# GpSimd's queue in a fused attention and expert layer: scatter of block 0 ahead of gather 3, the turn given ahead of each gather, the early ranks behind the last normalisation

## The chip, the cores and the metric

The kernel runs on one core of a Trainium2 chip. The metric is device time in microseconds, the median of several executions. The engines are TensorE (PE), VectorE (DVE), ScalarE (ACT), GpSimd (POOL) and SyncE (SP); "POOLq" in a row is POOL's instruction queue.

## What is computed

The reference is one transformer layer on 2 x 1024 tokens of width 256, all in float32:

```python
x = x + gated_linear_attention(layernorm(x))    # chunks of 128 tokens, 8 heads
h = layernorm(x)
w = top_p(softmax(h @ router_w.T), 0.9)         # 8 experts, ranks by probability
for e in range(8):
    out += (silu(h @ gate_w[e].T) * (h @ up_w[e].T)) @ down_w[e].T * w[:, e:e + 1]
x = x + out
```

Top-p keeps, for each token, the likeliest experts until their sum passes 0.9. For that, each expert needs the sum of the probabilities ranked before it (ties go by index).

## The kernel before

**Attention.** Eight chunk steps, each for both batch rows. The last two (`NCH-2` and `NCH-1`) also end in the normalised rows `x2n` and `v`, which `normalise2` (L804, DVE) writes and which SP stores to the DRAM tensor `token_rows`. `S["x2n_d"]` counts those writes (two a chunk, 16 in all), `S["mean2_d"]` counts the negated means (L794, one a chunk, 8 in all).

**Routing.** Tokens are ranked in two parts. For the first ("early") part, of 10 of the 16 token tiles, DVE compares (L744), and POOL does three elementwise operations of 128 x 640: one at L334, and a pair at L349 and L351, which count `S["rank_d"]` up to 5. DVE then waits for `rank_d` 5 and reduces (L762), writes `keep` (L764) and `wts` (L765), and copies the router's logits (L808), which PE waits for before the next router product.

**Expert blocks.** The kept tokens of each expert are packed in blocks of 256 tokens (two tiles of 128), at least three blocks an expert. Blocks run in one sequence, 0 to last. For each block b:

- DVE copies the block's indices to `idx_g` (`next_gather`, L841), POOL gathers 2 x 128 rows from DRAM into `xg` with two indirect DMAs (`gather(b)`, L339), DVE copies them to `xcur` (`take`, L846), PE transposes (L1309), ACT and DVE split into `xhi` and `xlo` (L596, L851).
- PE does gate and up products (L1286 to L1288) in two halves, ACT the SiLU (L602), DVE the product `hid` (L871), ACT its high part `hhi` (L609), DVE its low part `hlo` (L876), PE the down products into the bank `pVY` (L1322 to L1324).
- In `sum_out(b + 1)` ACT copies the block's output indices to `idx_s` (L615) and scales `pVY` into `ybuf` (L619, two operations), which counts `S["y_tile_d"]`. PE waits for `y_tile_d` j before it opens block j's sum in `pVY`.
- POOL adds `ybuf` to the output in DRAM with two indirect DMAs (`scatter(b)`, L368). `S["scattered"]` counts 32 a block when they have landed.

There is one `idx_s` and one `ybuf`, so ACT waits for a turn: `sum_out(j)` begins with `e.wait_ge(S["scatter_turn"], j)`. Turn 1 is given behind gather 1, and every later turn b + 1 by `scatter(b)`, once scatter b - 1 has landed.

**POOL's order.** Everything on POOL runs in the order of its program: gather 0, the rank pair, gather 1, gather 2, gather 3, scatter 0, and then a loop over b from 1 of gather b + 3 and scatter b. In block 2, ACT, PE and DVE run in program order too: DVE takes gather 3 (`take(3)`) and writes `idx_g` for gather 4 before it computes `hid` of block 2; ACT runs `sum_out(2)` behind `hhi` of block 2's first half.

Of the kernel before, what the change touches and what calls it, by code (L numbers as in the profile page):

```python
# [5 lines left out]
def gla_moe_layer(nc, x, Wq, Wk, Wkg1, Wkg2, bkg2, Wv, Wg, bg, Wo, rw, gate_w, up_w, down_w, out):  # L6
# [19 lines left out]
    NB, T, D = 2, 1024, 256  # L26
    NCH = T // P
# [31 lines left out]
    with ExitStack() as ctx:  # L59
# [3 lines left out]
        def sem(name):  # L63
            return ctx.enter_context(nc.semaphore(name))
# [105 lines left out]
        S = {name: sem(name) for name in names.split()}  # L170
# [114 lines left out]
        def _(e):  # L285
# [49 lines left out]
            def gather(b):  # L335
                e.wait_ge(S["idx_g_d"], b + 1)
                e.sem_inc(S["turn_pool"], 1)
                for u in range(2):
                    e.indirect_dma_start(out=xg[:, u, :], out_offset=None, in_=rows[:, :],  # L339
                                         in_offset=bass.IndirectOffsetOnAxis(ap=idx_g[:, u:u + 1], axis=0)).then_inc(S["gathered"], 16)  # L340
# [4 lines left out]
            e.wait_ge(S["xn_st"], 16 * early.stop // NB)  # L345
            gather(0)
            e.wait_ge(S["rank_d"], 3)
            e.wait_ge(S["mean2_d"], NCH)
            e.tensor_tensor(ranks_before[:, early], ranks_before[:, early], ties[:, early], ALU.add).then_inc(S["rank_d"], 1)  # L349
            e.wait_ge(S["rank_d"], 4)  # L350
            e.tensor_tensor(ranks_before[:, early], ranks_before[:, early], other, ALU.mult).then_inc(S["rank_d"], 1)  # L351
# [5 lines left out]
            e.wait_ge(S["xn_st"], 16 * NCH)  # L357


            def scatter(b, first=False):  # L360
                if not first:
                    e.wait_ge(S["scattered"], 32 * b)
                    e.sem_inc(S["scatter_turn"], 1)
                e.wait_ge(S["idx_s_d"], b + 1)
                e.wait_ge(S["y_tile_d"], b + 1)
                e.sem_inc(S["turn_pool"], 1)
                for u in range(2):
                    e.indirect_dma_start(out=sums[:, :], out_offset=bass.IndirectOffsetOnAxis(ap=idx_s[:, u:u + 1], axis=0),  # L368
                                         in_=ybuf[:, u * D:(u + 1) * D], in_offset=None, compute_op=ALU.add,
                                         bounds_check=TOK - 1, oob_is_err=False).then_inc(S["scattered"], 16)  # L370

            gather(2)
            gather(3)
            scatter(0, first=True)
            e.wait_ge(S["starts_d"], 1)
            last_block = e.value_load(starts[0:1, E + 1:E + 2], min_val=MINB * E - 1, max_val=MAXB * E - 1)
            with e.Fori(1, last_block) as b:
                gather(b + AHEAD)
                scatter(b)
            for u in range(2):  # L380
# [1334 lines left out]
```

## Time and profile before

| | |
|---|---|
| median of 3 executions | 400.72 us (400.56 to 401.11) |
| the profiled execution's own time | 401.95 us |
| its span, first to last instruction | 399.8 us |
| PE busy | 374.4 us, 94% of the span |
| DVE, ACT, POOL busy | 274.2, 206.5, 149.7 us |
| mean granted TensorE clock | 0.98 |
| PE's share of the chain that ended last | 83% |

All times of instructions are microseconds from the start of the span. The span is 2.15 us shorter than the profiled execution's own time, which in turn is 1.2 us above the median; differences between two kernels' spans are read as differences of their times. The three executions lie 0.55 us apart.

### The profile page before, as it was taken

How to read it: one execution, taken by the hardware profiler on the slowest of the kernel's cores; microseconds unless marked ns; L12 is line 12 of the kernel's file. 1: busy time of each engine (PE TensorE's matmuls, PEld its weight loads, DVE VectorE, ACT ScalarE, POOL GpSimd, SP SyncE). 2: the span in 40 equal slices, each digit the busy share in tenths (PEclk: the TensorE clock that was granted, in tenths of full speed). 3: DMA queues.
4: the chain of work that ended last, by engine and by line, in shares of the span. 5: the costliest groups of instructions: out<-in, count | busy, mean ns of one | idle time of the engine just before them, and what ended most of it. 6: DMA issues, size and time to landing. Idle time of an engine off the chain costs nothing.

```text
span 399.8 us, 9072 instructions
## 1 busy us (share of the span) xinstructions
PE 374.4 (94%) x3230; PEld 340.2 (85%) x3231; DVE 274.2 (69%) x610; ACT 206.5 (52%) x436; POOL 149.7 (37%) x139
## 2 busy tenths in 40 slices
PE   6999999999999899859999999999999999999990
PEld 6767777787786789759999999999999999999980
DVE  4799888898798879744776756844684774574430
ACT  3765787787665442234635445444654634643340
POOL 4000000000001512375665665655565564765553
PEclk9999999999999999988999999999999999999995
DMA  5911012310420231042383282383047355343342
GB/s 179 355 39 55 2 57 83 123 53 26 142 94 7 81 84 31 18 69 46 53 218 61 47 224 48 55 225 61 20 71 206 49 130 136 48 64 59 48 63 22
DMA packets 31277, 34.51 MB, mean 86 GB/s; under 512 B 7302, under 2 KB 25424, under 8 KB 31248
## 3 DMA queue, kind: packets, MB, share of 16 engines
q0 software_dynamic: 9792, 13.12, 19.6%
q1 hardware_dynamic: 19472, 19.93, 15.0%
q10 hardware_dynamic: 1984, 1.08, 0.9%
q8 instruction: 17, 0.28, 0.3%
q14 instruction: 12, 0.10, 0.1%
HBM read 23.06 MB, written 11.80 MB: 87 GB/s over the span
## 4 chain that ended last, share of the span: by engine, by line
PE 83%; DVE 5%; issue 4%; ACT 3%; POOL 2%; POOLq 1%; DVEq 0%; ACTq 0%
PE pS L1286 7%; PE pVY L1322 6%; PE pS L1287 6%; PE pS L1288 6%; PE pQG L1286 5%; PE pQG L1287 5%; PE pVY L1324 5%; PE pQG L1288 5%; PE pVY L1323 5%; PE pS L1374 4%; PE pVY L1235 3%; PE pX L1309 2%; PE pQG L1240 2%; PE pO L1442 2%; PE pX L1477 2%
## 5 line engine op out<-in xcount | busy, mean ns | idle before, releaser
L368 POOL DMA_INDIRECT out_dram<-ybuf,idx_s x48 | 80.6, 1680 | 61.0 <-ACT ybuf L619 49.7
L339 POOL DMA_INDIRECT xg<-token_rows,idx_g x54 | 56.7, 1049 | 61.9 <-DVE idx_g L841 41.2
L1322 PE MATMUL pVY<-whi,hhi 128*128 128x256 f32 x192 | 57.2, 298 | 4.2 <-ACT ybuf L619 4.2
L1286 PE MATMUL pS<-xhi,whi 128*128 128x256 f32 x192 | 57.1, 298 | 1.2 <-DVE xlo L851 0.8
L609 ACT ACTIVATE hhi<-masked 128x512 fp32r<-128x512 f32 x49 | 30.9, 630 | 50.6 <-DVE masked L871 49.2
L1287 PE MATMUL pS<-xlo,whi 128*128 128x256 f32 x192 | 54.7, 285 | 0.0
L1288 PE MATMUL pS<-xhi,wlo 128*128 128x256 f32 x192 | 54.6, 284 | 0.0
L1323 PE MATMUL pVY<-wlo,hhi 128*128 128x256 f32 x192 | 54.6, 284 | 0.0
L1324 PE MATMUL pVY<-whi,hlo 128*128 128x256 f32 x192 | 54.6, 284 | 0.0
L1286 PE MATMUL pQG<-xhi,whi 128*128 128x256 f32 x188 | 53.0, 282 | 0.0
L1287 PE MATMUL pQG<-xlo,whi 128*128 128x256 f32 x188 | 52.9, 282 | 0.0
L1288 PE MATMUL pQG<-xhi,wlo 128*128 128x256 f32 x188 | 52.8, 281 | 0.0
L876 DVE TENSOR_TENSOR hlo<-masked,hhi 128x512 fp32r<-128x512 f32 x49 | 33.7, 689 | 18.0 <-ACT hhi L609 17.6
L334 POOL TENSOR_TENSOR ties<-ties,earlier 128x640 f32<-128x640 f32 x1 | 1.5, 1546 | 116.5 <-DVE ties L744 116.5
L1286 PEld LDWEIGHTS pS<-xhi,whi 128*128 128x128 f32 x192 | 37.0, 192 | 5.3 <-DVE xlo L851 4.9
L1322 PEld LDWEIGHTS pVY<-whi,hhi 128*128 128x128 f32 x192 | 36.7, 191 | 4.6 <-ACT ybuf L619 4.4
L1287 PEld LDWEIGHTS pS<-xlo,whi 128*128 128x128 f32 x192 | 37.0, 193 | 0.0
L1288 PEld LDWEIGHTS pS<-xhi,wlo 128*128 128x128 f32 x192 | 36.8, 192 | 0.0
L602 ACT ACTIVATE masked<-pS 128x512 f32<-128x512 f32 x25 | 15.0, 598 | 42.3 <-PE pS L1288 42.3
L1323 PEld LDWEIGHTS pVY<-wlo,hhi 128*128 128x128 f32 x192 | 36.8, 192 | 0.0
L1324 PEld LDWEIGHTS pVY<-whi,hlo 128*128 128x128 f32 x192 | 36.7, 191 | 0.0
L1288 PEld LDWEIGHTS pQG<-xhi,wlo 128*128 128x128 f32 x188 | 35.4, 188 | 0.0
(303 smaller groups left out, 923.9 us busy)
## 6 DMA issues: line engine op xcount, KB each, us to landing
raw<-in_L_ffn_gate_w_dram SPq DMA_DIRECT2D x8, 512.0 KB, 3.9
raw<-in_L_ffn_up_w_dram SPq DMA_DIRECT2D x8, 512.0 KB, 5.2
raw<-in_L_ffn_down_w_dram SPq DMA_DIRECT2D x8, 512.0 KB, 6.1
out_dram<-x SPq DMA_DIRECT2D x7, 256.0 KB, 2.1
token_rows<-x2n SPq DMA_DIRECT2D x7, 256.0 KB, 2.2
xs<-in_L_attn_x_dram SPq DMA_DIRECT2D x2, 768.0 KB, 7.2
token_rows<-zrow SPq DMA_DIRECT2D x7, 132.0 KB, 6.9
xg<-token_rows,idx_g POOLq DMA_INDIRECT x54, 2.9
```

The costliest lines, as they stand in the source:

```text
L339: e.indirect_dma_start(out=xg[:, u, :], out_offset=None, in_=rows[:, :], in_offset=bass.IndirectOffsetOnAxis(ap=idx_g[:, u:u + 1], axis=0) ...
L368: e.indirect_dma_start(out=sums[:, :], out_offset=bass.IndirectOffsetOnAxis(ap=idx_s[:, u:u + 1], axis=0), in_=ybuf[:, u * D:(u + 1) * D], ...
L602: e.activation(gact[h][:], pG[h], ACT.Silu).then_inc(S[f"gact_d{h}"], 1)
L609: e.activation(hhi[h][:], hid[h][:], ACT.Copy).then_inc(S[f"hhi_d{h}"], 1)
L876: e.tensor_tensor(hlo[h][:], hid[h][:], hhi[h][:].bitcast(F32), ALU.subtract).then_inc(S[f"hlo_d{h}"], 1)
L1286: e.matmul(out_c, whi[q][:, w], x_hi[:, x], start=(k == 0), stop=False)
L1287: e.matmul(out_c, whi[q][:, w], x_lo[:, x], start=False, stop=False)
L1288: last = e.matmul(out_c, wlo[q][:, w], x_hi[:, x], start=False, stop=(k == KD - 1))
L1322: e.matmul(y, hhi[h][:, x], whi[q][:, w], start=opens, stop=False, skip_group_check=True)
L1323: e.matmul(y, hhi[h][:, x], wlo[q][:, w], start=False, stop=False, skip_group_check=True)
L1324: last = e.matmul(y, hlo[h][:, x], whi[q][:, w], start=False, stop=ends, skip_group_check=True)
L1374: last = e.matmul(to[:, u, r], k_inv[rows_of, b, :], q_pair[rows_of, :, b, :], start=True, stop=True, skip_group_check=True)
```

## The change

GpSimd's program is put in another order in three places.

1. Scatter 0 stands between gather 2 and gather 3; before, it stood behind gather 3.
2. In the loop, the wait for the landing of scatter b - 1 and the increment of `scatter_turn` stand ahead of gather b + 3; before, they stood between gather b + 3 and scatter b.
3. The rank pair (L349, L351) waits for `x2n_d` 16, all normalised rows, where it waited for `mean2_d` 8, all means.

```diff
             e.wait_ge(S["rank_d"], 3)
-            e.wait_ge(S["mean2_d"], NCH)
+            e.wait_ge(S["x2n_d"], NB * NCH)
             e.tensor_tensor(ranks_before[:, early], ranks_before[:, early], ties[:, early], ALU.add).then_inc(S["rank_d"], 1)
...
-            def scatter(b, first=False):
-                if not first:
-                    e.wait_ge(S["scattered"], 32 * b)
-                    e.sem_inc(S["scatter_turn"], 1)
+            def scatter(b):
                 e.wait_ge(S["idx_s_d"], b + 1)
                 e.wait_ge(S["y_tile_d"], b + 1)
                 e.sem_inc(S["turn_pool"], 1)
...
             gather(2)
+            scatter(0)
             gather(3)
-            scatter(0, first=True)
             e.wait_ge(S["starts_d"], 1)
...
             with e.Fori(1, last_block) as b:
+                e.wait_ge(S["scattered"], 32 * b)
+                e.sem_inc(S["scatter_turn"], 1)
                 gather(b + AHEAD)
                 scatter(b)
```

No operation and no DMA is added or taken away.

## Rows read from the trace of the kernel before

**Rows 1.** Whom PE waited for, longest in total first: total us, times, longest us

```profile
PE pVY L1322 <- ACT ybuf L619: 4.2, 1, 4.2
```

**Rows 2.** The same view for ACT

```profile
ACT idx_s L615 <- POOLq L363: 1.9, 1, 1.9
```

**Rows 3.** Timeline of PE, 168 to 186 us: start, duration, line, idle before

```profile
176.65 0.58 PE L1322 MATMUL pVY<-whi,hhi 128*128 128x256 f32 x1 [4.17 <-ACT ybuf L619]
...
179.38 0.41 PE L1286 MATMUL pS<-xhi,whi 128*128 128x256 f32 x1
...
182.79 0.30 PE L1287 MATMUL pS<-xlo,whi 128*128 128x256 f32 x1
```

**Rows 4.** Timeline of POOL, 166 to 172 us

```profile
166.03 1.89 POOL L339 DMA_INDIRECT xg<-token_rows,idx_g  x1 [8.23 <-DVE idx_g L841]
...
169.69 1.63 POOL L368 DMA_INDIRECT out_dram<-ybuf,idx_s  x1 [0.31 <-issue]
171.63 1.58 POOL L368 DMA_INDIRECT out_dram<-ybuf,idx_s  x1 [0.30 <-issue]
```

**Rows 5.** Timeline of ACT, 137 to 177 us

```profile
137.26 0.20 ACT L429 ACTIVATE rstd<-log_var 128x2 f32<-128x2 f32 x1
...
160.36 0.84 ACT L619 ACTIVATE ybuf<-pVY,wtile 128x256 f32<-128x256 f32 x2 [2.09 <-PE pVY L1324]
...
173.18 0.63 ACT L609 ACTIVATE hhi<-masked 128x512 fp32r<-128x512 f32 x1 [6.36 <-DVE masked L871]
...
175.77 0.82 ACT L619 ACTIVATE ybuf<-pVY,wtile 128x256 f32<-128x256 f32 x2
```

**Rows 6.** Windows: busy PE, PEld, DVE, ACT, POOL, granted clock, DMA share, GB/s

```profile
135.00:140.00 5.00, 3.51 (x32) 3.35 (x32) 4.53 (x10) 2.41 (x11) 3.06 (x2) 1.00 0.42 129
...
200.00:388.00 188.00, 187.16 (x1603) 183.32 (x1603) 115.83 (x224) 89.55 (x176) 109.03 (x81) 1.00 0.45 97
...
175.80:176.00 0.20, 0.00 (x0) 0.00 (x0) 0.00 (x0) 0.20 (x2) 0.01 (x1) 0.99 0.18 64
...
176.00:176.20 0.20, 0.00 (x0) 0.00 (x0) 0.00 (x0) 0.20 (x2) 0.00 (x0) 0.50 0.01 0
```

**Rows 7.** Timeline of DVE, 171 to 178 us

```profile
171.33 0.44 DVE L846 COPY xcur<-xg 128x528 f32<-128x528 f32 x1 [2.76 <-DMA xg<-token_rows,idx_g]
...
173.85 0.69 DVE L876 TENSOR_TENSOR hlo<-masked,hhi 128x512 fp32r<-128x512 f32 x1 [0.76 <-ACT hhi L609]
...
177.76 0.68 DVE L851 TENSOR_TENSOR xlo<-pX,xhi 128x512 fp32r<-128x512 f32 x1
```

**Rows 8.** POOL's line 363, the increment of the turn, in one stretch of 5 us (23 such)

```profile
L363 POOLq EVENT_SEMAPHORE  x1: 17/17/17, 203.6 to 203.6; - x1
```

**Rows 9.** The page's costliest groups: busy us, mean ns of one, idle us before

```profile
L339 POOL DMA_INDIRECT xg<-token_rows,idx_g x54 | 56.7, 1049 | 61.9 <-DVE idx_g L841 41.2
```

**Rows 10.** Timeline of POOL and DVE, 206 to 210 us

```profile
206.16 1.62 POOL L368 DMA_INDIRECT out_dram<-ybuf,idx_s  x1 [2.00 <-ACT ybuf L619]
...
209.51 0.43 DVE L846 COPY xcur<-xg 128x528 f32<-128x528 f32 x1
```

**Rows 11.** DMA issues: count and median us from issue to landing

```profile
xg<-token_rows,idx_g POOLq DMA_INDIRECT x54, 2.9
```

**Rows 12.** DVE's line 804: duration in ns min/median/max, first and last start

```profile
L804 DVE TENSOR_SCALAR x2n<-x,negmean,rstd x2: 1556/1622/1687, 136.0 to 137.4; 128x256 f32<-128x256 f32 x2
L804 DVE TENSOR_SCALAR v<-xn,negmean,rstd x2: 402/402/403, 139.0 to 139.4; 128x256 f32<-128x256 f32 x2
```

**Rows 13.** Timeline of POOL and DVE, 137 to 142 us

```profile
137.43 1.53 POOL L351 TENSOR_TENSOR ranks_before<-ranks_before,probs 128x640 f32<-128x640 f32 x1
...
141.12 0.69 DVE L1033 TENSOR_TENSOR xnT_lo<-pO,xnT_hi 128x512 fp32r<-128x512 f32 x1 [0.33 <-ACT xnT_hi L537]
141.73 0.81 DVE L762 TENSOR_REDUCE before<-ranks_before 128x80 f32<-128x640 f32 x1
```

**Rows 14.** DVE's line 846, the takes, in the whole span, columns as in rows 12

```profile
L846 DVE COPY xcur<-xg x24: 427/428/580, 161.2 to 379.1; 128x528 f32<-128x528 f32 x24
```

## The prediction

> **What bounds the kernel now.** I read the waits of PE first: PE is busy for 94% of the span and makes up 83% of the chain that ended last, so only what makes PE idle or slow can change the time. From block 1 on it has one long wait, for ACT's `ybuf` [rows 1]. Then the waits of ACT, to see why `ybuf` was late: ACT waited 1.9 us for POOL's line 363, the turn [rows 2]. Third, the timelines around that place. PE stood still for 4.17 us, from 172.48 to 176.65 [rows 3]. POOL issued scatter 0's second DMA at 171.63 [rows 4]. ACT had ended `hhi` at 173.18 + 0.63 = 173.81 and could have gone on, but began `ybuf` at 175.77 and ended it at 176.59 [rows 5]. The turn needs scatter 0 to have landed; it came 1.9 us behind 173.81, at 175.7, so that landing took at most 4.1 us from the issue of the second DMA. Fourth, the granted clock: full up to 176.0, half from there [rows 6]. PE's matmuls run at the lower of its two levels (1.2 instead of 2.4 GHz) until about 182.79, where they get shorter, 0.30 against 0.41 us [rows 3]. So the same wait costs twice: 4.17 us of pause and then 6.1 us at half clock. Elsewhere PE idles too and keeps its clock: 1.5 of the 5 us from 135 on, at a clock of 1.00 [rows 6].
>
> **Part 1, scatter 0 ahead of gather 3.** Scatter 0 needs block 0's `ybuf`, ready at 160.36 + 0.84 = 161.20 [rows 5]. POOL stands idle there, for 8.23 us ahead of gather 3 at 166.03 [rows 4]. Moved, scatter 0 starts at about 161.4 and takes 1.63 + 0.31 + 1.58 = 3.5 us, so it is through at 164.9; if both DMAs are stretched as gather 3's first was (1.89 us against a mean of 1.05 [rows 4, 9]), at 166.6. Gather 3's start is set by DVE's `idx_g` and stays, or moves by 0.6 at the worst. Its landing sets `take(3)` at 171.33, for which DVE waited 2.76 us [rows 7]; behind it stand, in program order, `hid`, `hhi` and `hlo` of block 2. These don't move. What moves is the turn: the second DMA is issued at about 163.4, lands by 163.4 + 4.1 = 167.5, and the turn may then be given behind gather 3's issue, some 3.4 us behind 166.03. Both lie ahead of 173.8.
>
> So `sum_out(2)` starts when `hhi` ends. `ybuf` runs from 173.81 to 174.63, by its 0.82 us [rows 5]. PE's other condition, `hlo`, ends at 173.85 + 0.69 = 174.54 [rows 7]. PE restarts at 174.70 instead of 176.65: **1.95 us** less. A pause of 4.17 - 1.95 = 2.2 us is left; what is late next is gather 3.
>
> **The clock.** Pauses that sum to 1.5 us in 5 left the clock at 1.00; the one of 4.17 us lost it 3.5 us after PE stopped, 172.48 to 176.0 [rows 3, 6]. A pause of 2.2 us is nearer the first, and ends 1.3 us before the moment of the fall. I take it that the clock holds. Then the 28 matmuls between 176.65 and 182.79 (12 down products, 16 others), 6.14 us at half clock, take 28 x 0.117 + 0.1 = 3.4 us; 0.117 is 187.16 / 1603, PE's time for one at full clock [rows 6]. That gives 2.7 us. Part of it returns: the next block needs `xlo`, which ended at 177.76 + 0.68 = 178.44 [rows 7], 1.85 us behind `ybuf`. With `ybuf` at 174.63 it ends at 176.5, while PE is through with the down products at 174.70 + 0.1 + 12 x 0.117 = 176.2. A wait of 0.35 us is uncovered that lay hidden behind slow matmuls. Net **2.35 us**.
>
> **Part 2, turn and wait ahead of the gathers.** In the loop the turn comes no earlier in effect: ACT waited for it once [rows 2]. But gather b + 3 now waits until scatter b - 1 has landed. Worked for one block: line 363 ran at 203.6 [rows 8], which bounds that landing. Gather 7 would start at 203.8; its two DMAs take 2 x 1.05 + 0.3 = 2.4 us [rows 9], so it ends at 206.2 and scatter 4 starts some 0.1 us behind its 206.16 [rows 10]. Nothing waits for that: the next turn is due a round later. The gather's second DMA is issued at 205.2 and lands at 208.1 by the median of 2.9 us [rows 11]; DVE takes it at 209.51 [rows 10]. The margin is 1.4 us. A landing that is later than that holds DVE's `take`, and behind it the next `idx_g`, the weight splits and the next `hid`. Cost **0**, hidden by that margin; without it, what the landing exceeds it by, in each block.
>
> **Part 3, ranks wait for `x2n`.** DVE's two `x2n` operations took 1556 and 1687 ns beside POOL's rank pair, `v` took 402 ns an operation after it [rows 12]: each of the first was held until one of POOL's had ended. After the change they end at about 136.8; `v` starts when ACT's `rstd` is there, at 137.46 [rows 5], and ends at 138.2. POOL then starts at 138.4 and with two operations of 1.53 us [rows 13] ends at 141.5. The reduction L762 needs them; it started at 141.73 [rows 13]. So the `x2n` rows come up to 1.4 us earlier, and the rank chain gives nearly all of that back, since the router's next product waits behind L762, L764, L765 and L808 in DVE's order. Against it stands a new neighbourhood: the pair now lies beside DVE's small copies (`wcur`, `idx_g`, `wtile`) ahead of `xlo` (L1033). The trace shows no such copy beside such an operation. Bounds: if not held, L762 starts at 141.6, **-0.15 us**; if held as `x2n` was [rows 12], `wtile` waits for POOL's second operation, `xlo` starts at 141.65 instead of 141.12 [rows 13], and L762 is 0.53 us late. The copies are nearest to L804 in kind (one operand, from SBUF), so I take **+0.5 us**. DVE and PE both run from here to gather 3 with little slack, so the shift arrives there whole.
>
> The Trainium skill bears on this choice. "SBUF — State Buffer", section "Who interferes with whom", says that VectorE and GpSimd share a pair of ports, that the later of the two is blocked for the whole of the other's instruction, and that copies and `tensor_scalar` can take part while reductions on trn2 can't; the L804 rows agree. "VectorE: DVE Perf Modes", section "Mode 2×_2P", makes it hang on shape: operands in SBUF and an even outermost dimension. A two-element copy meets that. By these pages part 3 costs the 0.5; were they not to hold for so small a copy, it would give 0.15. They speak against this part of the change.
>
> **Sum.** -1.95 - 2.35 + 0 + 0.5 = -3.8 us. The profiled execution's own time of 401.95 would be 398.15, its span 396.0. Its 401.95 lies 1.2 us above the median; taken off the median of 400.72, the forecast is **396.9 us**. With part 3 at its other bound it is 396.3.
>
> **Rivals.**
> - *The clock falls all the same.* For it: no row shows a pause of 2.2 us, between one that left the clock and one that lost it. Then the 2.35 us are gone: -1.95 + 0.5, 399.3 us. 15%.
> - *Gather 3 comes later and eats the gain.* Scatter 0 now issues beside the DVE chain that leads to `idx_g`, and each may hold the other. Some 1.1 us are free between 164.9 and 166.03. Were gather 3 late by 1 us, so would the restart be, and the pause 3.2 us: -0.95 + 0.5, 400.3 us with the clock lost, 397.9 with it held. 8%.
> - *POOL's loop becomes the bound: slower.* A round is now one chain: 1.93 us from scatter to its second DMA, up to 4.1 for the landing, 2.4 for the gather, 0.5 for steps between, 8.9 us in all. The rounds of the kernel take (379.1 - 171.3) / 22 = 9.44 us [rows 14]. With one DMA a round stretched by 0.84 us, as in [rows 4], it would be 9.75: 22 x 0.3 = 6.8 us, 403.7 us. It decides from 9.44 + 3.8 / 22 = 9.6 us. For it: the stretched DMA. Against: the mean of 54 is 1.05 us [rows 9]. 7%.
> - *The head loses its clock.* Between 141 and 144 us PE now has pauses up to 1.5 us with small products between. Six microseconds at half clock would cost 2.7 again: 399.6 us. 5%.
> - *Nothing measurable changes*, because `sum_out(2)` is held by something the waits don't name: 400.7 us. 5%.
>
> **How the numbers follow.** The forecast has 60%, with a range of its own of 395.7 to 398.0. To leave out no more than 2 in 10, the range must take in both cases of a fallen clock: 395.7 to 399.8. Above lie the slow loop, the change without effect and part of the late gather. About 0.2%, 0.8 us, is what a measurement of this kernel can tell from no change. Faster by more: 60 + 15 + 5 + half of the late gather, 84%. Same: 6%. Slower: 10%, the loop and a late gather with a lost clock.
>
> **What would show it.** Right: PE's wait for `ybuf` near 2.2 us, ACT's wait for the turn gone, a clock of 1.00 from 170 to 190 us, scatter 0 at 161.4 to 165 us, gather 3 between 166.0 and 166.6, `x2n` at 0.4 us an operation, L762 at about 142.2. Wrong: a later gather 3, DVE waiting for `xg` in each round, POOL without a pause between gather and scatter, or half clock behind PE's pause.

## The result and the profile after

| | before | changed |
|---|---|---|
| median of the runs of this comparison, us | 400.92 (400.32 to 405.19, 10 runs) | 406.23 (402.22 to 408.45, 10 runs) |
| profiled execution, own time / span, us | 401.95 / 399.8 | 407.73 / 405.7 |
| mean granted clock of TensorE | 0.980 | 0.976 |

The ratio is 1.0091, with an interval of 1.0052 to 1.0131: the change makes the kernel slower. The ratios here and below leave out runs more than 1.5% above the fastest of their kernel and are not quotients of the medians; this one stands for 3.6 us (2.1 to 5.3), while the medians differ by 5.3 us. The forecast was 396.9 us with a range of 395.7 to 399.8: the time moved the other way and lies outside the range.

The profile of the kernel before is not its usual execution. Its mean granted clock is 0.980 and its own time 401.95 us. Of the 109 executions of that kernel that were timed beside the experiments, 78 have a mean clock of 0.987 or 0.988, and these took 399.95 to 401.72 us. Differences between spans are therefore larger here than differences between medians.

The new order of POOL moves every line behind it by a line or two: the gather is still L339, the scatter is L365 (was L368), the turn L376 (was L363), `ybuf` L618, `idx_g` L840, the take L845.

Where PE waited, after the change (total us, times, longest us; here and below, groups in between are left out at "..."):

```profile
PE pS L1285 <- DVE xlo L850: 4.0, 6, 1.0
...
PE pVY L1321 <- ACT ybuf L618: 2.7, 2, 2.2
...
PE pZ L1234 <- DVE logits L807: 1.3, 1, 1.3
```

The long wait for `ybuf` [rows 1] has shrunk from 4.17 to 2.21 us, as forecast. Two waits are new: the router's product waits for DVE's `logits`, and gate and up products wait for `xlo`, which comes from the takes. PE's wait of 1.49 us for `x2n` before the router's first product (`PE pX L1457 <- DVE x2n L804: 1.5, 1, 1.5` before) is gone: part of that pause has moved behind the next gate products. The same view for ACT and for POOL, of the changed kernel:

```profile
ACT idx_s L614 <- POOLq L376: 7.6, 9, 2.7
```

```profile
POOL xg L339 <- issue: 80.7, 45, 8.2
...
POOL out_dram L365 <- issue: 14.8, 46, 1.1
```

ACT waits for the turn 9 times instead of once [rows 2]. The idle time ahead of POOL's gathers now stands under "issue", which means that the view names nobody who ended it; the chain below shows that the landing of the scatter before it fills most of that time. For DVE's `idx_g`, their main wait before [rows 9], the gathers wait only 2 times. The scatter, which used to wait for `ybuf`, now follows the gather at once. The page's chain that ended last says the same. It was PE for 83% of the span and is now:

```profile
PE 52%; DMA 15%; issue 11%; POOL 6%; DVE 6%; ACT 4%; DVEq 1%; POOLq 1%; ACTq 1%; SPq 0%
DMA out_dram<-ybuf,idx_s 8%; POOL out_dram L365 4%; DMA xg<-token_rows,idx_g 4%; PE pS L1373 4%; PE pS L1285 3%; PE pVY L1234 3%; PE pS L1287 3%; PE pS L1286 3%; PE pVY L1321 3%; PE pVY L1323 2%; PE pQG L1285 2%; PE pVY L1322 2%; PE pQG L1286 2%; PE pQG L1287 2%; PE pQG L1239 2%
```

One round of that chain, in order of time (start, duration, what):

```profile
229.94 3.76 DMA out_dram<-ybuf,idx_s
...
233.73 0.02 POOLq L376
...
233.90 0.80 issue
234.71 0.32 POOL xg L339
```

And POOL's timeline over the same round (start, duration, idle before in brackets):

```profile
225.00 1.01 POOL L339 DMA_INDIRECT xg<-token_rows,idx_g  x1 [3.13 <-issue]
226.32 1.40 POOL L339 DMA_INDIRECT xg<-token_rows,idx_g  x1 [0.30 <-issue]
228.02 1.62 POOL L365 DMA_INDIRECT out_dram<-ybuf,idx_s  x1 [0.30 <-issue]
229.94 1.57 POOL L365 DMA_INDIRECT out_dram<-ybuf,idx_s  x1 [0.30 <-issue]
234.71 1.01 POOL L339 DMA_INDIRECT xg<-token_rows,idx_g  x1 [3.19 <-issue]
236.03 0.98 POOL L339 DMA_INDIRECT xg<-token_rows,idx_g  x1 [0.30 <-issue]
237.31 1.63 POOL L365 DMA_INDIRECT out_dram<-ybuf,idx_s  x1 [0.30 <-issue]
```

The reader can add up the round. From the first scatter DMA to the second: 229.94 - 228.02 = 1.92 us. Until it has landed: 3.76. Until the gather's first DMA starts: 234.71 - 233.70 = 1.01, of which 0.80 is the pause between the queue's release of the gather and its start. Until the next scatter: 237.31 - 234.71 = 2.60. Together 9.29 us, with nothing stretched. The round from gather to gather here is 9.71, since one gather DMA took 1.40 us instead of 0.98. One later round took 12.01 us (gathers at 253.93 and 265.94), because a scatter DMA and its landing were stretched:

```profile
258.87 6.08 DMA out_dram<-ybuf,idx_s
```

**Where the time arises.** PE restarts in block 2 at 178.19 us, against 176.65 before [rows 3]. I split the difference there.

- The changed trace runs 0.64 us late from the start (POOL's L334 starts at 122.70, before at 122.04).
- Gather 2 starts at 158.91, before at 155.41: 2.86 us later, once those 0.64 are off. The windows below show the clock in that stretch.
- The pause in block 2 is 1.95 us shorter. 0.64 + 2.86 - 1.95 = 1.55, the restart is 1.54 late.
- From the restart to the end: 405.7 - 178.19 = 227.5 us against 399.8 - 176.65 = 223.15, 4.4 us more. Up to the end of PE's last product (393.41 against 388.84) it is 3.0 us; that understates what the loop costs PE, since the stretch before holds 6.1 us at half clock and this one 2.9. The other 1.3 us lie behind PE's last product. The last block's scatter starts 2.54 us behind it (395.95), before 0.99 us (389.83): it stands in POOL's order behind the last round, whose gather waited for a landing although no block takes its rows.

Windows of the changed kernel (columns as in rows 6):

```profile
143.00:143.40 0.40, 0.00 (x0) 0.00 (x0) 0.37 (x4) 0.00 (x0) 0.31 (x1) 1.00 0.00 0
143.80:144.00 0.20, 0.20 (x2) 0.20 (x2) 0.00 (x0) 0.00 (x0) 0.20 (x1) 0.50 0.09 21
...
150.20:150.40 0.20, 0.20 (x3) 0.20 (x3) 0.20 (x1) 0.00 (x0) 0.00 (x0) 0.50 0.00 0
150.40:150.60 0.20, 0.20 (x3) 0.20 (x3) 0.17 (x2) 0.00 (x0) 0.00 (x0) 0.85 0.00 0
...
177.60:177.80 0.20, 0.00 (x0) 0.00 (x0) 0.20 (x1) 0.20 (x2) 0.20 (x1) 0.92 0.31 84
177.80:178.00 0.20, 0.00 (x0) 0.00 (x0) 0.20 (x1) 0.20 (x1) 0.20 (x1) 0.50 0.88 211
...
181.00:181.50 0.50, 0.50 (x5) 0.50 (x5) 0.29 (x2) 0.00 (x0) 0.41 (x1) 0.82 0.49 31
```

The clock fell in the head at about 143.6, at the end of PE's new pause for `logits` (1.25 us, up to 143.67), and stayed at its lower level until 150.4. It fell a second time at 177.8, inside the shortened pause of block 2, and came back in 181.0 to 181.5.

### The profile page after: what moved, and what is told of

It reads as the page before. It is cut to its first block, busy times and chain, and to the rows that moved or that the text cites. A ratio compares the mean times of both kernels' runs of the same rounds, so it can differ in the third digit from the quotient of the medians.

```text
span 405.7 us, 9072 instructions
## 1 busy us (share of the span) xinstructions
PE 377.2 (93%) x3230; PEld 342.7 (84%) x3231; DVE 274.4 (68%) x610; ACT 206.3 (51%) x436; POOL 150.9 (37%) x139
## 4 chain that ended last, share of the span: by engine, by line
PE 52%; DMA 15%; issue 11%; POOL 6%; DVE 6%; ACT 4%; DVEq 1%; POOLq 1%; ACTq 1%; SPq 0%
DMA out_dram<-ybuf,idx_s 8%; POOL out_dram L365 4%; DMA xg<-token_rows,idx_g 4%; PE pS L1373 4%; PE pS L1285 3%; PE pVY L1234 3%; PE pS L1287 3%; PE pS L1286 3%; PE pVY L1321 3%; PE pVY L1323 2%; PE pQG L1285 2%; PE pVY L1322 2%; PE pQG L1286 2%; PE pQG L1287 2%; PE pQG L1239 2%
## 5 line engine op out<-in xcount | busy, mean ns | idle before, releaser
L339 POOL DMA_INDIRECT xg<-token_rows,idx_g x54 | 57.5, 1065 | 106.2 <-issue 80.7
L365 POOL DMA_INDIRECT out_dram<-ybuf,idx_s x48 | 80.9, 1685 | 19.5 <-issue 14.8
L334 POOL TENSOR_TENSOR ties<-ties,earlier 128x640 f32<-128x640 f32 x1 | 1.5, 1544 | 117.2 <-DVE ties L743 117.2
L1285 PEld LDWEIGHTS pQG<-xhi,whi 128*128 128x128 f32 x188 | 35.4, 188 | 0.0
```

The lines of the kernel that those rows point to most:

```text
L1285: e.matmul(out_c, whi[q][:, w], x_hi[:, x], start=(k == 0), stop=False)
```

## The experiments

Twelve kernels, each timed in five rounds against the kernel before on the same chip. The first four take the change apart.

**1. Scatter 0 ahead of gather 3, nothing else.**

```
             gather(2)
-            gather(3)
             scatter(0, first=True)
+            gather(3)
```

> Scatter 0 ahead of gather 3, nothing else changed. Theory (three causes that add: a shorter pause in block 2, a head that loses its clock through the ranks' wait, and a POOL loop that has become one chain through the loop's order): this part is the good one. PE's pause in block 2 falls from 4.2 to 2.2 to 3.0 us (the turn still stands behind gather 4 in POOL's queue, so up to 0.8 us of the gain may be missing), nothing else moves, 1 to 4 us faster, depending on whether the clock survives the pause. Rival (moving scatter 0 is what hurts, by holding gather 3 and DVE's chain): gather 3 more than 0.5 us later in relation to idx_g, and no gain or a loss.

Measured: 398.21 us (397.32 to 403.54) against 400.89; ratio 0.9935, interval 0.9895 to 0.9976. Its span is 395.6, 4.2 us under the one before; the forecast's two terms for this part are 1.95 + 2.35 = 4.3. POOL's timeline of this kernel, then its windows, then two of DVE's takes:

```profile
162.18 1.63 POOL L368 DMA_INDIRECT out_dram<-ybuf,idx_s  x1 [4.36 <-ACT ybuf L619]
...
166.12 1.88 POOL L339 DMA_INDIRECT xg<-token_rows,idx_g  x1 [0.32 <-issue]
```

```profile
174.00:176.00 2.00, 1.14 (x9) 1.17 (x10) 1.69 (x5) 1.71 (x5) 1.29 (x2) 1.00 0.41 104
```

```profile
186.84 0.43 DVE L846 COPY xcur<-xg 128x528 f32<-128x528 f32 x1
...
375.00 0.43 DVE L846 COPY xcur<-xg 128x528 f32<-128x528 f32 x1
```

Gather 3 starts at 166.12, before at 166.03 [rows 4]: it was hardly moved, but it now starts right behind scatter 0, which was 0.8 us later than forecast (162.18 instead of 161.4). The clock holds through the pause, now 2.28 us. The gathers still wait for `idx_g` 18 times. PE runs at full clock in the loop, and from the take at 186.84 to the last, 20 rounds on, there are 188.16 / 20 = 9.41 us a round. That is the pace of PE in this kernel. The rounds are uneven: many take 9.2 us, others 9.6 to 10.3.

**2. The wait and the turn ahead of the gather in the loop, nothing else.**

```
             def scatter(b, first=False):
-                if not first:
-                    e.wait_ge(S["scattered"], 32 * b)
-                    e.sem_inc(S["scatter_turn"], 1)
...
             with e.Fori(1, last_block) as b:
+                e.wait_ge(S["scattered"], 32 * b)
+                e.sem_inc(S["scatter_turn"], 1)
                 gather(b + AHEAD)
```

> The loop's order alone. Theory: POOL's round becomes scatter DMA to scatter DMA 1.9 us, landing 3.8, 0.2, 0.8 from the release to the gather's first DMA, 2.6 for the gather, in all 9.3 us, and 9.7 to 10 where a DMA is stretched; PE's own rounds are 9.24 (9.7 with a list). POOL has no pause between gather and scatter any more and waits over 3 us ahead of each gather; DVE waits for xg, PE for xlo; slower than before by 2 to 6 us. The pause in block 2 stays at 4.2 us. Rival (the loop's order is harmless and the loss is all in the head): within 0.8 us of before.

Measured: 404.29 us (403.11 to 407.96) against 400.89; ratio 1.008, interval 1.0041 to 1.0119. Waits of POOL and DVE, then POOL's timeline, all of this kernel:

```profile
POOL xg L339 <- issue: 85.1, 46, 8.2
...
DVE xcur L845 <- DMA xg<-token_rows,idx_g: 12.4, 11, 2.8
```

```profile
176.36 1.01 POOL L339 DMA_INDIRECT xg<-token_rows,idx_g  x1 [3.15 <-issue]
...
385.21 1.01 POOL L339 DMA_INDIRECT xg<-token_rows,idx_g  x1 [4.19 <-issue]
```

POOL's round is (385.21 - 176.36) / 22 = 9.49 us, against PE's 9.41 in experiment 1, and DVE's takes wait for their rows 11 times. The end is late as well. The last block's scatter, in experiment 1 and here:

```profile
385.75 1.56 POOL L382 DMA_INDIRECT out_dram<-ybuf_last,idx_last  x1 [1.36 <-ACT ybuf_last L651]
```

```profile
391.62 1.56 POOL L381 DMA_INDIRECT out_dram<-ybuf_last,idx_last  x1 [0.30 <-issue]
```

It starts 1.0 us behind PE's last product there (384.76) and 2.5 here (389.08). The part that was costed at nothing costs 3.4 us in the medians; the ratio stands for 3.2 (1.6 to 4.8).

**3. The ranks' wait, nothing else.**

```
-            e.wait_ge(S["mean2_d"], NCH)
+            e.wait_ge(S["x2n_d"], NB * NCH)
```

> The ranks' wait alone. Theory: x2n at 0.4 us an operation, L762 within 0.2 us of where it was, but PE has a pause of about 1.25 us ahead of the second router product with only small products around it, and the clock falls there in some executions: 0 to 3 us slower, with a spread between executions of some 3 us, where before has 0.5. Rival (DVE's copies held by POOL cost 0.5 us and the clock is chance): 0.5 us slower in each execution with little spread.

Measured: 402.80 us (402.52 to 404.26) against 400.89; ratio 1.0045, interval 1.0018 to 1.0072. The spread is narrow where it was expected wide. The mean granted clock is 0.976 to 0.983 in all twelve runs. PE's timeline and windows of this kernel:

```profile
141.54 0.28 PE L1288 MATMUL pS<-xnT_hi,wlo 128*128 128x256 f32 x1
143.07 1.85 PE L1235 MATMUL pZ<-rw_sb,x2nT 128*128 128x8 f32 x8 [1.25 <-DVE logits L808]
```

```profile
141.80:142.00 0.20, 0.02 (x1) 0.00 (x0) 0.20 (x1) 0.00 (x0) 0.20 (x1) 0.81 0.00 0
...
142.00:144.00 2.00, 0.93 (x5) 0.96 (x5) 0.89 (x4) 0.00 (x0) 1.68 (x2) 0.50 0.26 68
144.00:146.00 2.00, 2.00 (x19) 2.00 (x19) 0.58 (x3) 0.33 (x2) 0.00 (x0) 0.50 0.25 68
```

PE's new pause for `logits` is again 1.25 us, but the clock is at its lower level from about 141.9, just after PE stopped at 141.82. In this execution the pause as such can't have set off the fall; what came before it were the router's products of 8 columns, a pause of 0.45 us and six gate products. The filler of experiment 4 stands in the pause; how it helps where the fall comes this early is not shown.

**4. The same with filler for PE.** Between the gate products of chunk 0 and the router's next product, the head gets 16 products of 128 columns whose result nobody reads.

```
-            e.wait_ge(S["mean2_d"], NCH)
+            e.wait_ge(S["x2n_d"], NB * NCH)
...
                     first_hidden(pG[0], 0, 0, None, (0,))
+                    keep_clock(8, pVY)
                     route(n)
```

> The ranks' wait alone, and eight idle products of PE in its pause ahead of the second router product (they write a bank that nobody reads). Theory (the loss of 1.9 us is the clock, lost around that pause): the clock is 1.00 from 142 to 150 us in most executions, gather 2 starts at about 155.5, and the time is within 0.8 us of before. Rival (the loss is POOL holding DVE's copy of idx_g and the later ranks): 401.5 to 403 us as without the fill, at full clock.

Measured: 401.37 us (400.72 to 402.39) against 401.06; ratio 1.0, interval 0.9977 to 1.0023. Windows, then DVE's timeline:

```profile
142.00:144.00 2.00, 2.00 (x18) 2.00 (x19) 1.26 (x4) 0.15 (x1) 1.64 (x2) 1.00 0.00 0
```

```profile
139.91 1.16 DVE L841 COPY idx_g<-flat 128x2 uint32<-128x2 uint32 x1 [0.48 <-PE pO L1352]
```

DVE's `idx_g` copy is still held by POOL, for 1.16 us, but the loss is gone, within 0.9 us. Seven of the twelve runs have a mean clock of 0.987 or 0.988; experiment 3 had none above 0.983. So what the ranks part costs is the clock, not the DVE time.

**5. Order and loop together, without the ranks.**

```
-            e.wait_ge(S["x2n_d"], NB * NCH)
+            e.wait_ge(S["mean2_d"], NCH)
```
(against the changed kernel)

> The change without its third part. Theory: the head as before, the pause in block 2 2.2 us, the loop bound by POOL: 0 to 4 us slower than before, and 1 to 3 us faster than the change. Rival (the head is the whole loss): faster than before by 3 us or more.

Measured: 401.93 us (399.64 to 406.82) against 400.89; ratio 0.9997, interval 0.9962 to 1.0033. The gain of experiment 1 and the loss of experiment 2 cancel. In the profiled execution, of 406.29 us and the second slowest of the twelve, the head's clock fell even without the ranks part (windows):

```profile
144.00:146.00 2.00, 1.85 (x14) 1.88 (x15) 0.26 (x3) 0.00 (x0) 0.60 (x1) 0.63 0.48 135
```

**6 and 7. Is POOL's chain the bound?** Two kernels issue only the first of the two scatter DMAs of each block, so half of the output rows are not added. One has the loop order of before, one that of experiment 2.

```
-                for u in range(2):
+                for u in range(1):
```
(in the scatter; the waits count 16 a block)

> The kernel before with only the first of the two scatter DMAs of each block (the second half of each block's rows isn't added): the partner of the half scatter in the new loop order. POOL is not the bound here; the turn of block 1 comes 1.9 us earlier, so PE's pause in block 2 is 2.3 us instead of 4.2: 1 to 4 us faster than before, 397 to 400 us. Rival: none of it, 400.9 us, if the turn is not what ends that pause.

> The loop's order alone, with only the first of the two scatter DMAs of each block (the second half of each block's rows isn't added to the output). Theory (POOL's round is a chain of scatter DMA, landing, 0.2 + 0.8, gather): without the second DMA's 1.9 us the chain is 7.4 us, under PE's 9.24, POOL has a pause between gather and scatter again, and the time is that of the same half scatter in the loop's old order, within 0.8 us. Rival (the early wait costs in another way, for instance a later gather that meets the weight loads): slower than that by 2 us or more, as with whole scatters (3.4 us).

Measured: 398.65 us (398.16 to 404.57) in the old order and 398.61 (398.12 to 401.0) in the new, against 401.06; ratios 0.9929 and 0.9928 (intervals 0.9902 to 0.9955 and 0.9901 to 0.9956). POOL's waits and timeline in the new order:

```profile
POOL xg L339 <- DMA out_dram<-ybuf,idx_s: 59.1, 16, 5.3
...
POOL out_dram L365 <- ACT ybuf L618: 30.0, 17, 3.0
```

```profile
204.76 1.62 POOL L365 DMA_INDIRECT out_dram<-ybuf,idx_s  x1 [1.02 <-ACT ybuf L618]
```

With one scatter DMA, the chain is the 1.92 us shorter, POOL waits for `ybuf` again, and the order of the loop costs nothing measurable. The last block's scatter starts 1.0 us behind PE's last product again. The gather still waits for the landing, 16 times; that wait costs only when the round is full. The old order too gains from one DMA: PE's pause in block 2 falls to 2.2 us, because the turn is given earlier. That is part 1's gain, reached in another way. The two kernels also move half the scatter traffic; since they share that, it can't explain that the orders take the same time, but how much of the cure is the shorter chain and how much the emptier queues was not separated.

**8. Both gains wanted: scatter 0 first, and the turn early for block 1 only.** The wait and the turn stand ahead of gather 4, outside the loop; the loop starts at 2 in its old order.

```
             gather(2)
+            scatter(0, turn=False)
             gather(3)
-            scatter(0, first=True)
+            e.wait_ge(S["scattered"], 32)
+            e.sem_inc(S["scatter_turn"], 1)
+            gather(1 + AHEAD)
+            scatter(1, turn=False)
...
-            with e.Fori(1, last_block) as b:
+            with e.Fori(2, last_block) as b:
```

> Scatter 0 ahead of gather 3, and the turn of block 1 alone given ahead of gather 4; from block 2 on the loop is that of before. It takes the gain of the first part and of the turn given early where ACT waited for it, without the wait ahead of each gather. Theory: as fast as the kernel with scatter 0 moved alone, 396 to 399 us, since there the turn no longer held ACT. Rival (the early turn is worth something by itself): 0.3 to 0.8 us faster than that kernel.

Measured: 398.69 us (397.29 to 400.03) against 401.06; ratio 0.9918, interval 0.9887 to 0.9948. Its fastest run and that of experiment 1 are 0.03 us apart: the early turn brings nothing measurable beyond scatter 0's place.

**9 and 10. The rest of the pause in block 2.** Experiments 1 and 8 with 16 filler products ahead of PE's wait for `ybuf` there.

```
                 turn_x(j + 1)
+                keep_clock(fill, pO)
                 if not first:
                     e.wait_ge(S["y_tile_d"], j)
...
-                        pe_block(j, q, q, False)
+                        pe_block(j, q, q, False, fill=8 if first and q == 0 else 0)
```

> Scatter 0 moved alone, and eight idle products of PE (into a bank nobody reads) in the pause of block 2, about 1.9 of its 2.2 us. Theory (what is left of that pause costs the clock in some executions, which is why the times with scatter 0 moved spread from 397.3 to 403.5 us): the same fastest time, 397.3 us, and a median nearer to it, 397.5 to 398.2, with few executions above 399. Rival (the slow executions of that kernel come from elsewhere, the head or the DMAs): the spread stays, the median is 398.2 to 398.7.

> The same idle products in the kernel that also gives block 1's turn ahead of gather 4. Theory: 397.3 to 398 us, the best of the versions, as the one with scatter 0 moved and filled. Rival: as above, 398.2 to 398.7 us.

Measured: 397.93 us (397.5 to 401.63) and 398.97 (397.53 to 401.88) against 401.01; ratios 0.9932 (0.9894 to 0.997) and 0.9952 (0.9924 to 0.998). The first is the lowest median of all, but can't be told from that of experiment 1. Eight of its twelve runs lie within 397.5 to 398.0, and four remain at 399.9 to 401.6. The filler in block 2 doesn't remove these. In the profiled execution of the second, the clock of block 2 is at 1.00 and that of the head is lost (windows):

```profile
144.00:146.00 2.00, 1.75 (x14) 1.78 (x15) 0.37 (x4) 0.00 (x0) 0.71 (x1) 0.68 0.48 135
```

**11 and 12. Is the whole worse than its parts, and why?** By the medians the parts alone sum to -2.7 + 3.4 + 1.9 = +2.6 us, and the whole measured +5.3. By the ratios it is -2.6 + 3.2 + 1.8 = +2.4 against +3.6, and each of these four has an interval of 1 us or more to either side: that the whole is worse than its parts is not shown. The whole change with the head's filler of experiment 4, and with that and the filler of block 2:

```
                     first_hidden(pG[0], 0, 0, None, (0,))
+                    keep_clock(8, pVY)
                     route(n)
```

> The whole change with 16 filler products in PE's new pause of the head. The parts alone add up to +2.6 us (-2.7 order, +3.4 loop, +1.9 ranks), the whole change measured +5.3; order and loop together +1.0. If all that the ranks part adds in the whole change is the clock of the head, this runs like order and loop together: 401.9 us, at most 402.6, with a clock of 1.00 from 142 to 150 us. If the ranks part adds something else beside the new loop (shifted meetings of transfers, the clock in block 2), it stays above 403.5.

> The same, and 16 more filler products in PE's pause of block 2. If the pause of 2.2 us lost the clock often, as in the profiled run of the whole change, this is 1 to 2 us faster than with the filler in the head alone; if POOL's loop sets the end anyway, a lost clock in block 2 costs nothing at the end and both take the same time within 0.6 us.

Measured: 400.79 us (399.82 to 405.04) and 401.58 (400.09 to 404.47) against 401.34; ratios 0.9975 (0.9936 to 1.0014) and 0.9998 (0.9962 to 1.0033). Windows of the first, then its waits of PE:

```profile
142.00:144.00 2.00, 2.00 (x20) 2.00 (x19) 1.26 (x4) 0.00 (x0) 1.55 (x3) 1.00 0.00 0
...
176.00:178.00 2.00, 1.85 (x14) 1.65 (x15) 1.69 (x5) 1.38 (x3) 1.70 (x2) 1.00 0.27 68
```

```profile
PE pVY L1321 <- ACT ybuf L618: 2.7, 2, 2.2
```

Filler in the head alone takes the whole change from 1.0091 back to 0.9975, at the level of order and loop without the ranks (0.9997), within the intervals of some 0.4%. So what the ranks part adds in the whole change goes by way of that stretch of PE. The clock of block 2 held here through the same pause of 2.2 us in which it fell in the changed kernel's profile; filling that pause too brought nothing. The clock is not the whole of the spread: experiment 11's profiled execution (402.87 us, mean clock 0.991) holds a round of 12.06 us with a landing of 6.05, as the changed kernel's does, and one execution of the changed kernel took 406.52 us at a mean clock of 0.987.

## Why the prediction was wrong

**Part 1, scatter 0 ahead of gather 3: right in place, and the pause in size.** The pause went from 4.17 to 2.21 us in the changed kernel, and gather 3 was hardly moved. The room was tighter than forecast: scatter 0 of experiment 1 started 0.95 us behind the end of `ybuf` (162.18, 161.23), not 0.2, and used up the 1.1 us that were to be free ahead of gather 3.

**The clock term of 2.35 us: too large for the median, and not safe.** Part 1 and this term were to bring 4.3 us. The spans moved by 4.2 and the medians by 2.7. The profile of the kernel before lies 1.06 us above its median, the profile of experiment 1 lies 0.51 below its own, and 2.7 + 1.06 + 0.51 = 4.25. The forecast took the whole price of 6.1 us at half clock out of an execution with a mean clock of 0.980, where most executions have 0.987 or 0.988. Over 399 us that is about 3 us less of missing clock (an estimate). It then took the same 1.2 us off both kernels, as if that distance to the median would stay once the clock held. If the pause gave its 1.95 us in the median too, some 0.7 of the 2.7 us are left for the clock. Nor is the clock sure to hold: through a pause of 2.2 to 2.3 us it held in the profiles of experiments 1, 6, 7, 8 and 11 and fell in those of the changed kernel and of experiment 5. So the first rival (15%) came true in two profiles of seven. Its effect on the whole change was not separated: where POOL's loop also holds PE back, filling the pause gave no measurable gain (experiment 12), though there the clock held without it.

**Part 2, costed at 0: the step that failed.** The forecast compared one gather's landing with one take and found a margin of 1.4 us. It did not ask what the round as a whole sums to against PE's pace, except in a rival, where it set 8.9 us against 9.44. The first of these was off, the second was not:

- The round is 9.29 us when nothing is stretched. The 0.5 us allowed "for steps between" were 1.01 from the landing to the gather's start and 0.30 from the gather to the scatter; the landing was 3.76 where 4.1 had been allowed. The 0.80 us between the queue's release and the gather's start was the piece not seen. Rows 8 give the turn at 203.6, and a gather "would start at 203.8" was an assumption; it starts a microsecond later than the turn. With that, the margin of 1.4 us that the forecast gave the take is 0.6.
- PE's pace is 9.41 us a round at full clock (experiment 1), near the 9.44 of the rival.

So where the forecast saw 0.5 us of slack a round, there is 0.1. A stretched DMA uses it up, rounds of 9.4 to 9.9 us are common, and POOL's mean round is 9.49 us in experiment 2. That is 22 x 0.08 = 1.8 us over PE's pace by the last gather, and the sum for one block also left out the end, where the last scatters stand behind the last round. In experiment 2 PE's 20 rounds from the take at 190.04 to the last (379.15) take 1.0 us more than in experiment 1, and the last block's scatter starts 1.5 us later behind PE's last product. That places 2.5 of the 3.4 us; the rest is not placed. The rival "POOL's loop becomes the bound", given 7%, is what happened, and experiments 6 and 7 bear it out: with 1.92 us less in the chain, the same order costs nothing measurable. The Trainium skill, "DMA: Bandwidth & Descriptors", section "Rules for kernel authors", advises to issue a DMA early and wait on its semaphore late. The new loop does the reverse, waiting for a landing of 3.76 us before it issues the next gather, and the trace agrees with the rule.

**Part 3, +0.5 us: wrong mechanism and too small.** DVE's timeline of the changed kernel:

```profile
136.60 0.74 DVE L803 TENSOR_SCALAR x2n<-x,negmean,rstd 128x256 f32<-128x256 f32 x2 [0.28 <-ACT rstd L428]
...
139.45 1.14 DVE L840 COPY idx_g<-flat 128x2 uint32<-128x2 uint32 x1 [0.48 <-PE pO L1351]
140.51 0.15 DVE L863 COPY wtile<-wcur 128x2 f32<-128x2 f32 x1
...
142.23 0.82 DVE L761 TENSOR_REDUCE before<-ranks_before 128x80 f32<-128x640 f32 x1 [0.84 <-POOL ranks_before L351]
```

`x2n` is no longer held, as forecast: two operations in 0.74 us where they took 1.6 each [rows 12]. The small copy `idx_g` was held by POOL's first operation, 1.14 us for two elements, as the section "Who interferes with whom" of the Trainium skill's "SBUF — State Buffer" had it. But `wtile` got through in 0.15 us, between POOL's two operations, and the reduction started at 142.23 - 0.64 = 141.59 against 141.73 [rows 13]: 0.14 us early, the other of the two bounds. The price came from the clock, the rival "the head loses its clock" (5%). Gather 2 was 2.86 us late in the changed kernel; alone the part measured +1.9 us, and with filler the loss is gone, in experiments 4 and 11. The forecast had the pauses in view ("up to 1.5 us with small products between"). The one row it had on pauses in the head, 1.5 us of pause in 5 at a clock of 1.00 [rows 6], is a single pause of 1.49 us, longer than the new one. So the length of the pause does not tell the two apart. What differs is the neighbourhood: ahead of the old pause PE ran 28 products of 128 columns without a break, while the new one follows 8 router products of 8 columns, pauses of 0.25 and 0.44 us and 6 gate products, and has router products behind it. The clock fell there in both profiles of kernels with the late ranks and no filler, at the end of the pause in one and at its start in the other. That no run of experiment 3 has a mean clock above 0.983 says that it falls in nearly every run. Which part of the neighbourhood does it is open.

**The sum.** By the parts alone, in the medians: -2.7 where -4.3 was forecast (part 1 with the clock), +3.4 where 0 was (part 2), +1.9 where +0.5 was (part 3). The whole: +5.3, or 3.6 by the ratio, where -3.8 was forecast. Part 2 takes back what part 1 gained (experiment 5), and part 3 makes a loss of it.

**Left open.** Whether the ranks part costs more in the whole than alone: alone it is 1.8 us (0.7 to 2.9), in the whole the ratio falls from 1.0091 to 0.9975 with the head's filler, about 4.7 us, with an interval of some 2 us to either side. 2.86 us are the late gather 2. For more there are two candidates. One is the clock of block 2, which fell in the changed kernel's profile and held in experiment 11's. The other is how the transfers then meet. No run tells these apart. Nor is it shown why the head's clock falls in some executions without the ranks part, as in the profiles of experiments 5, 7 and 10; that the slower runs of experiments 1 and 9 are such executions is argued from these, not shown.

## What to carry to other kernels

Before a wait is moved ahead of an issue in a loop, add up the whole ring that it closes, from a trace and including the time from release to start, and set it against the pace of the bound engine. If the two are within the size of one stretched transfer, the cost is not zero. Look at the end of the program too, where the last work stands behind the last turn of the ring. Before a stall is priced from one profile, compare that execution's mean clock with those of the other executions. And a pause that an edit opens in TensorE's stream is to be priced with its clock and its neighbourhood, not by its length; filler products where nothing else is ready are a cheap test of it.

Of this change only the first part is worth keeping: scatter 0 ahead of gather 3, the rest as it was, at 398.2 us (experiment 1), against 400.9. With filler in block 2 it is 397.9 against 401.0, which can't be told from it.

## What the runs showed of the hardware

- From the release of an indirect gather in POOL's queue to the start of its first DMA 0.80 us pass (233.90 to 234.71), and 0.30 between two such DMAs. In the changed kernel's chain a scatter with accumulation landed 3.76 to 3.96 us after the start of its second DMA, and once 6.08.
- The granted clock has no single pause behind which it falls. In block 2 it fell 3.5 us after PE stopped [rows 3, 6] in the kernel before, 1.8 us after in the changed kernel (175.98 to 177.8), and not at all in 2.2 us in experiments 1, 6, 7, 8 and 11. In experiments 2 and 3 PE stood for 4.1 us there and the clock fell only when it had started again (restart at 176.56, fall at 176.8; restart at 179.03, fall at 179.5). In the head it fell at the end of a pause of 1.25 us in the changed kernel and 0.1 us into it in experiment 3. A stretch at the lower level (1.2 GHz) lasted 6.8 us in the head of the changed kernel and in block 2 of the kernel before, and 3.4 in block 2 of the changed kernel and of experiment 2.
- POOL's operation of 128 x 640 held a DVE copy of two elements for 1.14 us, and the next such copy, between two of POOL's operations, took 0.15.
